# Post-LN attention and FFN layer: last residual block loaded by quarters, last variance earlier, first chunk's sums two groups behind, last chunk centred from the mean's bank

### Which function is being tuned?

```python
def _layernorm(x, axis=-1, eps=1e-5):
    m = jnp.mean(x, axis=axis, keepdims=True)
    v = jnp.var(x, axis=axis, keepdims=True)
    return (x - m) / jnp.sqrt(v + eps)
...
def fake_quant_weight(w, bits=BITS):
    qmax = 2.0 ** (bits - 1) - 1
    scale = jnp.max(jnp.abs(w)) / qmax
    wq = jnp.clip(jnp.round(w / scale), -qmax - 1, qmax) * scale
    return w + jax.lax.stop_gradient(wq - w)
...
h = qat_lora_linear(hidden_states, W_fc, b_fc, A_fc, B_fc)
h = jax.nn.gelu(h, approximate=False)
h = qat_lora_linear(h, W_proj, b_proj, A_proj, B_proj)
...
x = _layernorm(x + attn(x))
x = _layernorm(x + ffn(x))
```

### What does the change do?

The residual of token block 3 is issued by quarters, each as soon as the two feature blocks of block 0 that lie under it are normalised, with a semaphore for each quarter. The operation that finishes block 3's variance (`moments(3)`) stands before, not after, five other VectorE operations. In chunk 0 the sums of a block follow two `down` groups behind instead of one. In the last chunk the mean is not copied to SBUF: ScalarE squares it from its PSUM bank, and VectorE centres from that bank and divides, 512 elements an operation instead of 256.

```diff
@@ -215,7 +215,7 @@
     HI2 = [at("HI2_%d" % i, [128, TC], BF16, 190976 + 512 * i) for i in range(2)]
     LO2 = [at("LO2_%d" % i, [128, TC], BF16, 192000 + 512 * i) for i in range(2)]
 
-    OSX = [at("OSX%d" % i, [128, TC], F32, 193024 + 1024 * i) for i in range(8)]
+    OSX = [at("OSX%d" % i, [128, 2 * TC], F32, 193024 + 2048 * i) for i in range(4)]
     MB2 = at("MB2", [128, TC], F32, 180736)
     RS2 = at("RS2", [128, TC], F32, 181760)
 
@@ -283,7 +283,8 @@
     s_nrm = sem("s_nrm")
     d_ax = [sem("d_ax%d" % i) for i in range(4)]
     s_ax = sem("s_ax")
-    d_x2 = [sem("d_x2_%d" % i) for i in range(4)]
+    d_x2 = [sem("d_x2_%d" % i) for i in range(3)]
+    d_x3 = [sem("d_x3_%d" % i) for i in range(4)]
 
     s_mxr = sem("s_mxr")
     d_mx = sem("d_mx")
@@ -326,6 +327,7 @@
     s_acc = sem("s_acc")
     s_hi = sem("s_hi")
     s_lo = sem("s_lo")
+    s_msq = sem("s_msq")
     s_ln = sem("s_ln")
     s_rs = sem("s_rs")
     s_o1 = sem("s_o1")
@@ -505,7 +507,7 @@
         for n in range(8 * NTC):
             t, dc = n // 8, n % 8
             e.wait_ge(s_o2, n + 1)
-            src = OSX[dc] if t == NTC - 1 else OST[n % 4]
+            src = OSX[dc // 2][:, TC * (dc % 2):TC * (dc % 2) + TC] if t == NTC - 1 else OST[n % 4]
             e.dma_start(out[128 * dc:128 * dc + 128, TC * t:TC * t + TC],
                         src[:, 0:TC]).then_inc(d_out[n % 4], 16)
         for i in range(4):
@@ -557,9 +559,12 @@
         for dst, src in ((AFT, aFCp), (APT, aPRp), (BSF, bFCp), (BSP, bPRp)):
             e.wait_ge(s_qk, NG - 6)
             e.dma_start(dst[:, :], src[:, :]).then_inc(d_ad, 16)
-        e.wait_ge(s_xt, 8)
-        for o in range(0, 4096, 1024):
-            e.dma_start(XR[0][:, o:o + 1024], xP[:, 12288 + o:13312 + o]).then_inc(d_x2[3], 16)
+
+
+        for i in range(4):
+            o = 1024 * i
+            e.wait_ge(s_xt, 2 * i + 2)
+            e.dma_start(XR[0][:, o:o + 1024], xP[:, 12288 + o:13312 + o]).then_inc(d_x3[i], 16)
 
 
     def pe(e):
@@ -818,8 +823,8 @@
         for t in range(NTC):
             for oc in range(32):
                 up(t, oc)
-                if t == 1 and oc == 1:
-                    statistics(0, 7)
+                if t == 1 and oc < 2:
+                    statistics(0, 6 + oc)
                 if t > 1 and oc == 6:
                     totals(t - 1)
             e.wait_ge(s_gelu, 32 * t + (24 if t else 28))
@@ -837,7 +842,9 @@
                 down(t, dc)
                 if dc == 2 and t in (1, 3, 5):
                     adapt((t + 1) // 2)
-                if by_blocks(t):
+                if t == 0:
+                    statistics(t, dc - 2)
+                elif by_blocks(t):
                     if dc == 2:
                         statistics(t, 0)
                     statistics(t, dc - 1)
@@ -974,6 +981,10 @@
                         e.wait_ge(s_acc, 2 * (n - 9))
                     e.activation(TSF[n % 2][:, 0:TC], y2(t, dc),
                                  AF.Square).then_inc(s_sq2, 1)
+
+        e.wait_ge(s_o2, 8 * NTC - 8)
+        e.wait_ge(s_stm, STM[NTC])
+        e.activation(RS2[:, :], BK[6][:, 0:TC], AF.Square).then_inc(s_msq, 1)
         deviations(NTC - 1)
 
 
@@ -1159,8 +1170,10 @@
         for s in range(32):
             nb, ds = s // 8, s % 8
             y = XR[nb % 3][:, 512 * ds:512 * ds + 512]
-            if ds == 0:
+            if nb < 3 and ds == 0:
                 e.wait_ge(d_x2[nb], 16 * 4)
+            elif nb == 3 and ds % 2 == 0:
+                e.wait_ge(d_x3[ds // 2], 16)
             e.wait_ge(s_wom, s + 1)
             e.tensor_add(y, BK[s % 4][:, 0:512], y).then_inc(s_y, 1)
             if s in (11, 19, 27):
@@ -1179,11 +1192,11 @@
                 normal(mb, md)
         for md in (6, 7):
             centred(2, md)
+        moments(3)
         normal(2, 4)
         factor(0)
         for md in (5, 6, 7):
             normal(2, md)
-        moments(3)
         round_piece(36)
         quant_step(37)
         for md in range(0, 8, 2):
@@ -1196,21 +1209,17 @@
 
         def centre(t, dc):
             n = 8 * t + dc
-            if t < NTC - 1:
-                if n >= 4:
-                    e.wait_ge(d_out[n % 4], 16 * (n // 4))
-                o = OST[n % 4]
-            else:
-                o = OSX[dc]
-            e.tensor_sub(o[:, 0:TC], y2(t, dc), MB2[:, :]).then_inc(s_o1, 1)
+            if n >= 4:
+                e.wait_ge(d_out[n % 4], 16 * (n // 4))
+            e.tensor_sub(OST[n % 4][:, :], y2(t, dc), MB2[:, :]).then_inc(s_o1, 1)
 
         def divide(t, dc):
             n = 8 * t + dc
             if dc == 0:
                 e.wait_ge(s_rs, t + 1)
             e.wait_ge(s_o1, n + 1)
-            o = OST[n % 4] if t < NTC - 1 else OSX[dc]
-            e.tensor_mul(o[:, 0:TC], o[:, 0:TC], RS2[:, :]).then_inc(s_o2, 1)
+            o = OST[n % 4]
+            e.tensor_mul(o[:, :], o[:, :], RS2[:, :]).then_inc(s_o2, 1)
 
 
         def gather(t, dc):
@@ -1266,6 +1275,8 @@
             if t:
                 divide(t - 1, 7)
                 e.wait_ge(s_o2, 8 * t)
+            if t == NTC - 1:
+                break
             e.wait_ge(s_stm, STM[t + 1])
             e.tensor_copy(MB2[:, :], BK[6][:, 0:TC]).then_inc(s_l2, 1)
             e.wait_ge(s_l2, 3 * t + 1)
@@ -1273,10 +1284,21 @@
             e.wait_ge(s_l2, 3 * t + 2)
             e.scalar_tensor_tensor(RS2[:, :], BK[7][:, 0:TC], 1e-5, RS2[:, :], ALU.add,
                                    ALU.subtract).then_inc(s_l2, 1)
-        for dc in range(8):
-            centre(NTC - 1, dc)
-        for dc in range(8):
-            divide(NTC - 1, dc)
+
+        e.wait_ge(s_msq, 1)
+        e.scalar_tensor_tensor(RS2[:, :], BK[7][:, 0:TC], 1e-5, RS2[:, :], ALU.add,
+                               ALU.subtract).then_inc(s_l2, 3)
+        mean = BK[6][:, 0:TC].unsqueeze(1).broadcast_to([128, 2, TC])
+        dev = RS2[:, :].unsqueeze(1).broadcast_to([128, 2, TC])
+        y = XA[:, 12288:16384].rearrange("p (c x) -> p c x", c=8)[:, :, 256:512]
+        for i in range(4):
+            e.tensor_sub(OSX[i][:, :].rearrange("p (c x) -> p c x", c=2), y[:, 2 * i:2 * i + 2, :],
+                         mean).then_inc(s_o1, 2)
+        e.wait_ge(s_rs, NTC)
+        for i in range(4):
+            o = OSX[i][:, :].rearrange("p (c x) -> p c x", c=2)
+            e.wait_ge(s_o1, 8 * NTC - 6 + 2 * i)
+            e.tensor_mul(o, o, dev).then_inc(s_o2, 2)
 
     with nc.Block("main") as blk:
         blk.sync(sp)
```

### What does the profiler show before the change?

How to read it: one execution, slowest core, us unless ns; L and a number is a source line. 1 busy time by engine, 2 the same in 40 slices (tenths; PEclk the granted TensorE clock), 3 DMA queues, 4 the chain that set the end, 5 groups by cost and what they waited for, 6 DMA issues and landing times.

```text
span 1034.6 us, 23195 instructions; the slowest of 8 cores (1028.3 to 1034.6 us)
## 1 busy us (share of the span) xinstructions
PE 942.3 (91%) x8156; PEld 638.4 (62%) x8172; DVE 576.6 (56%) x1171; ACT 622.5 (60%) x943; POOL 64.3 (6%) x113
## 2 busy tenths in 40 slices
PE   4998889888888888899888999999999999999995
PEld 1343444444444444444376888888888888888884
DVE  4469787887889988669797303214041231503214
ACT  1347999999999989888543243443524435253441
POOL 4000111111112111200000000000000000000000
PEclk9999999999999999999899999999999999999998
DMA  9932334343678655984457100000000000100002
GB/s 130 164 111 66 103 117 126 106 126 110 189 178 191 175 177 147 282 246 134 152 161 254 35 1 22 22 12 32 2 32 12 17 27 1 42 2 27 17 12 72
DMA packets 35584, 99.04 MB, mean 96 GB/s; under 512 B 4688, under 2 KB 13136, under 8 KB 35088
## 3 DMA queue, kind: packets, MB, share of 16 engines
q0 software_dynamic: 15504, 52.96, 20.5%
q1 hardware_dynamic: 19968, 44.60, 13.7%
HBM read 97.54 MB, written 8.39 MB: 102 GB/s over the span
## 4 chain that ended last, share of the span: by engine, by line
PE 61%; ACT 14%; DVE 10%; issue 10%; DMA 4%; POOL 1%; ACTq 0%; DVEq 0%; SPq 0%; POOLq 0%
PE PSD L809 17%; PE PSD L784 10%; ACT PT L898 8%; PE PSD L618 7%; PE PS L784 5%; PE BIG L784 5%; DVE QK L1116 3%; DMA XA<-xP 2%; PE PSD L630 2%; ACT HH L954 2%; PE PSD L582 2%; PE PS L809 2%; ACT RD L858 1%; PE PSD L729 1%; PE PS L652 1%
## 5 line engine op out<-in xcount | busy, mean ns | idle before, releaser
L898 ACT ACTIVATE PT<-PSD 128x1024 bf16<-128x1024 f32 (+1 forms) x288 | 272.9, 979 | 16.7 <-PE PSD L618 12.3
L809 PE MATMUL PSD<-HH,RTP 128*128 128x256 bf16 x1856 | 214.1, 273 | 2.6 <-ACT HH L954 2.6
L618 PE MATMUL PSD<-QK 96*64 96x512 bf16 (+7 forms) x1280 | 174.3, 352 | 32.8 <-ACT PT L898 16.5
L809 PEld LDWEIGHTS PSD<-HH,RTP 128*128 128x128 bf16 x1856 | 180.4, 98 | 30.5 <-issue 9.7
L618 PEld LDWEIGHTS PSD<-QK 96*64 96x64 bf16 (+1 forms) x1280 | 62.3, 109 | 120.8 <-issue 112.0
L784 PE MATMUL PSD<-XA,RTF 128*128 128x256 bf16 x1104 | 126.0, 273 | 3.3 <-ACT HH L954 3.3
L1135 DVE TENSOR_SCALAR PT<-PT 128x1024 bf16<-128x1024 bf16 (+3 forms) x288 | 107.1, 378 | 32.4 <-ACT PT L898 30.4
L784 PEld LDWEIGHTS PSD<-XA,RTF 128*128 128x128 bf16 x1104 | 106.5, 98 | 18.4 <-issue 5.0
L1243 DVE TENSOR_SCALAR UPt<-PSD,SML 128x256 bf16<-128x256 f32 x8 | 3.9, 483 | 197.2 <-PE PSD L830 197.2
L1254 DVE TENSOR_TENSOR XA<-PTMP,XA 128x256 bf16<-128x256 f32 x64 | 27.2, 425 | 121.2 <-ACT PTMP L963 121.2
L963 ACT ACTIVATE PTMP<-PSD,BPRS,SML 128x256 f32<-128x256 f32 x58 | 32.6, 562 | 101.2 <-PE PSD L814 101.2
(11 more groups left out here) (209 smaller groups left out, 1213.2 us busy)
## 6 DMA issues: line engine op xcount, KB each, us to landing
STG<-wFCr POOLq DMA_DIRECT2D x32, 512.0 KB, 3.9
STG<-wPRr POOLq DMA_DIRECT2D x32, 512.0 KB, 4.8
QX<-wFCr SPq DMA_DIRECT2D x20, 512.0 KB, 7.5
STG<-wPRr SPq DMA_DIRECT2D x20, 512.0 KB, 5.6
XR<-xP POOLq DMA_DIRECT2D x16, 512.0 KB, 8.9
out<-OST SPq DMA_DIRECT2D x56, 128.0 KB, 1.9
STG<-wFCr SPq DMA_DIRECT2D x12, 512.0 KB, 8.7
XR<-wPRr SPq DMA_DIRECT2D x10, 512.0 KB, 6.3
```

The costliest lines, as they stand in the source:

```text
L618: mm = e.matmul(PSD[slot][64 * hf:64 * hf + 64, 512 * i + at:512 * i + at + ext], KH[c % 2][i][0:rows, 128 * kt + 64 * hf:128 * kt + 64 * ...
L809: e.matmul(dnb(t, dc), RTP[dc][:, 128 * f:128 * f + 128], HH[:, TC * f:TC * f + TC], start=(f == 0), stop=False)
L898: e.activation(heads2(PTB[a % NPT], 0, ext), heads2(PSD[j % 2], 0, ext), AF.Exp, scale=ISQ).then_inc(s_exp, 1)
```

### How long did it take before?

| what | value |
|---|---|
| time, median of 3 runs | 1035.62 us (1035.01 to 1036.07) |
| the profiled execution: its own time | 1036.16 us |
| the profiled execution: span of the slowest core | 1034.6 us (cores 1028.3 to 1034.6 us) |
| mean granted TensorE clock, by core | 0.989 to 0.993 |
| busy: PE, DVE, ACT | 942.3, 576.6, 622.5 us (91%, 56%, 60%) |
| chain that ended last: PE, ACT, DVE, issue, DMA | 61%, 14%, 10%, 10%, 4% |
| TensorE busy in 520 to 525 us | 2.08 of 5.00 us |
| TensorE busy in 560 to 570 us | 5.93 of 10.00 us |
| granted clock in 500 to 505 us | 0.50 |

### Faster or slower?

Change in run time: -0.95%.

The changed kernel takes 1025.73 us (median of 4 runs, 1024.81 to 1026.65) against 1035.84 us for the kernel before on the same chip: a ratio of 0.9905 with a 95% interval of 0.9891 to 0.9919, so 10.1 us less.

What follows compares the result with a forecast made beforehand. The prediction took TensorE to bound the kernel, through its idle and slow time at four places: 1035.6 - 10.9 (first three together) - 0.5 (tail) = 1024.2 us. It predicted 1024.3 us, range 1020.0 to 1029.5.

Steps and rivals of the forecast that it cites:

- The projection: End of the output projection: stall for the late residual load and low clock after it go, moving later work 6.2 us forward.
- the lead of the first quarters: Residual load by quarters: the first ones are issued six groups ahead, so the additions no longer stall TensorE.
- The variance: Before GELU: finishing block 3's variance earlier removes TensorE's 3.30 us idle, putting TensorE 9.3 us ahead in all.
- meet VectorE's queue again: In the first chunk additions queue behind weight pieces on VectorE, only 6.2 us ahead, so TensorE waits there again.
- Chunk 0: First feed-forward chunk: the 3.83 us wait goes in its old form; it ends about 577.7 instead of 588.6, gaining 10.9 us.
- the fourth addition: First chunk's limit on VectorE: moves from 575.60 to about 569.4 us, then its square and two groups of 3.6 us.
- The end: Last chunk's tail: a 0.42 us copy goes, but store issue limits; only the earlier first store counts, 0.5 us.
- The feared way to slower: Early quarters compete with W_proj fetches, the projection stalls twice with falling clock, about 1039 us; slower by over 0.2%: 0.03.

### Why was the prediction right, and where it was not?

The forecast was 1024.3 us, a gain of 11.4; measured were 1025.73 us against 1035.84 us before, 10.1 us less. Stretches and waits below are read from one profiled execution of each kernel; a ratio is a kernel's time over that of the kernel before on the same chip.

**Main cause.** About half is the end of the output projection. Before, VectorE's first addition of the last token block waited for all four parts of a late residual load (2.75 us on the slowest core), TensorE stood for 2.1 to 3.6 us, and on all cores a group of matmuls after it ran slow. With a wait for each quarter the stretch from 486 us to the last projection group takes 18.83 us on every core instead of 22.3 to 24.8. With this part alone in the kernel before the ratio is 0.9953, 4.9 us of 1035.8; with it taken out of the changed kernel the ratio is 0.9956 instead of 0.9905. Most of the other half is chunk 0, by the sums that follow two groups behind: taking them back lengthens the stretch from the last projection group to the chunk's last `down` group from 67.6 to 71.0 us, and the ratio becomes 0.9957. That is no better than the late load by quarters alone, so the early variance and the new tail add nothing to it that shows in the time. The sums' own gain was measured only with the other parts in place.

**The projection (6.2 us forecast).** The terms were read right on core 0, the slowest core then: 24.59 us became 18.83, 5.8 us. The mean core won 4.6. Why it works was wrong. The forecast argued with the lead of the first quarters and the short last one; with all four issued together and late, but each addition waiting for its own quarter, the kernel took 1024.22 us (a ratio of 0.9914) and the stretch the same 18.83 us. Splitting the wait was enough.

**The variance (3.1 us ahead of GELU).** That the idle would go was right: 3.30 us became 0.41 on every core. The forecast missed a part: on five of eight cores before, though not on core 0, the first sixteen matmuls after the idle ran slow. The timeline of core 1, kernel before:

```profile
522.88 3.51 PE L784 MATMUL PSD<-XA,RTF 128*128 128x256 bf16 x16 [3.30 <-ACT HH L954]
```

After the change they take 1.91 us on all cores. The forecast also said that TensorE would meet VectorE's queue again in chunk 0, and this is stronger than it had it. Alone on the kernel before the part brings nothing, 1034.33 us against 1032.56 us and a ratio of 1.0010 (0.9999 to 1.0021). Taken out of the changed kernel it costs nothing that can be measured: the ratio is 0.9916 against 0.9905, each inside the other's interval, and the mean span 1021.4 us against 1021.2 us in a kernel on the same chip that has it. An idle of 3.3 us in the profile, with the low clock behind it, was worth 0 us.

**Chunk 0 (the three parts together 10.9 us and not the 15 of their waits).** That not all waits could be won was right, and for the reason given: the additions stand behind weight pieces on VectorE. The place was wrong. The forecast let the fourth addition be the limit, at 569.4 us on core 0, with two groups of 3.6 us behind its square (they start 3.82 us apart). There it started at 567.06, and TensorE came to its sum at 568.25 without a wait. In the changed kernel TensorE waits for the first addition, 0.8 to 1.8 us, on one core each for the second and the third as well, and on four of eight cores the clock falls after a wait in this chunk. The size was right for core 0 (5.8 us up to the last projection group and 72.47 - 66.53 = 5.9 behind it, 11.7) and too large for the others: the mean core won 4.63 + 3.54 = 8.2 us up to the end of chunk 0. This is the mis-sized term. All of it had been read from core 0, whose wait in chunk 0, 3.83 us, was the longest of the eight (the others had 0.3 to 2.7 us each time). Nothing shows that core 0 is slow in general: in sixteen executions of the same kernel on another chip seven different cores are the slowest, core 0 in two. The slowest core after is core 5, which won 7.7 us in all; it came to the stretch that the change shortens 1.2 us later than before. So that the forecast lies only 1.4 us from the time is partly luck: its 10.9 us were too many for the mean core, whose whole span shrank by 8.8, and the time shrank by 10.1 because the cores also lie closer together.

**The end (0.5 us).** About right: from the last matmul of the sums to the end of the span it is 10.51 us before and 10.06 after on core 5, 10.81 before (1023.79 to 1034.6) and 10.42 after on core 0. The mean of the eight cores is 10.94 before and 10.15 after, 0.79 us less, and this is all that the stretch behind chunk 0 shrinks by. The five kernels with the new tail take 448.90 to 449.05 us for that stretch on the mean, the three without it 449.62 to 449.84. The tail was not run by itself.

The Trainium skill, "VectorE: DVE Perf Modes", gives (N+151)/0.96 ns for a fp32 `tensor_tensor` of N elements in the section "The TRN2 errata — SBUF-src ops pay a fixed extra latency per instruction"; an estimate by that rule is 691 ns for 512 elements and 424 for 256. The trace agrees: 0.68 us for the wide subtractions and multiplications, 0.42 for the narrow ones. Its section "Why PSUM operands drop a tier" says that an operand in PSUM caps fp32 work at the 1x rate. The trace agrees in that the mean in a PSUM bank costs nothing extra: 0.68 us with it (L1295) as with both operands in SBUF (L1301).

**The feared way to slower** (early quarters in the way of the weight fetches, the projection stalling twice) did not show: from 440 us to the end of the projection no core had a wait of over 0.6 us.

### What carries over to other kernels?

A wait for the last part of a load that is used part by part is worth splitting before anything is done about when the load starts; here the split alone brought the half, and with it in place the earlier issue added nothing. An idle stretch of the bottleneck engine is worth only what the next meeting with another engine leaves of it: follow the other engine's queue to that meeting, and see whether the change moves it too. A gain read from the slowest core of one execution is easily too large, since in the next execution another core is the slowest; read all cores, and take the spread as a term.

### What did the runs show of the hardware that was not expected?

How long TensorE stands does not say whether its clock falls. In the changed kernel with one wait for the whole load, core 5 idled 3.38 us and went on at a granted clock of 1.00 (eight matmuls in 1.89 us), while core 1 idled 2.27 us and its next eight took 3.47; in the kernel before core 4 idled 2.12 us and the next eight took 3.36. Even the same idle goes both ways: in the kernel before every core stood 3.30 us ahead of GELU, and the next sixteen matmuls took 2.7 to 3.6 us on five cores (core 1 at a granted clock of 0.53) and 1.91 on cores 0, 3 and 6 (core 0 at 1.00). The two levels are seen in the weight loads of the projection in the kernel before, core 0 (timeline of the weight loads; the granted clock is 0.50 in 500 to 505 us):

```profile
501.70 0.15 PEld L729 LDWEIGHTS PSD<-XA,WOB 128*128 128x128 bf16 x1 [0.28 <-issue]
502.13 0.15 PEld L729 LDWEIGHTS PSD<-XA,WOB 128*128 128x128 bf16 x1 [0.28 <-issue]
502.56 0.15 PEld L729 LDWEIGHTS PSD<-XA,WOB 128*128 128x128 bf16 x1 [0.28 <-issue]
...
507.94 1.61 PEld L729 LDWEIGHTS PSD<-XA,WOB 128*128 128x128 bf16 x8
```

The first three follow each other by 0.43 us, a matmul of 512 columns at 1.2 GHz. The last line is eight loads at a granted clock of 1.00, 2.4 GHz: (1.61 - 0.10) / 7 = 0.216 us from one to the next, where 0.10 us is the length of a single load at this level. The Trainium skill, "TensorE: Matmul & The Clock Gate", section "Wait — 56ns, not 53.3ns?", gives 426.7 ns and 215.7 ns from start to start at the two levels, and the trace agrees with both. The section "What's actually happening" says that the activity monitor runs free of the kernel, so that the same program can be gated at different points; that fits a fall of the clock that the length of the idle does not foretell, and no run here shows it by itself.

What about 3 us of waiting cost therefore differed by core, and the metric took the worst: with one wait for the whole load instead of one for each quarter the mean span was 2.9 us longer and the time 4.3.
